# Causal mask of transposed attention scores: from matmuls with the identity to a select of GpSimd on the probabilities

## The chip, the cores and the metric

The kernel runs on one core of a Trainium2 chip. The metric is the device time of one execution in microseconds (us). Engines are named as in the profile: PE (TensorE matmul) with PEld (its weight loads), DVE (VectorE), ACT (ScalarE), POOL (GpSimd) and SP (SyncE, which issues the DMAs).

## What is computed

Sixteen sequences of 256 rows and 256 features go through three attention layers of 16 heads of 16 features each. Layer 0 is causal self-attention, layer 1 attends to a context, followed by a feed-forward block, layer 2 attends to the context under a key mask. Each ends in a layernorm. The part that the change touches is the causal mask of layer 0:

```python
energy = jnp.einsum('bhsk,bhtk->bhst', Q, K)
lengths = jnp.sum(energy[:, :, 0, :] != 0, axis=-1)
energy = jnp.where(cols[None, None, None, :] >= lengths[:, :, None, None], -jnp.inf, energy)
if causal:
    energy = jnp.where(cols[None, :] > cols[:, None], -jnp.inf, energy)
score = jax.nn.softmax(energy / jnp.sqrt(jnp.asarray(dk, energy.dtype)), axis=-1)
out = jnp.einsum('bhst,bhtk->bhsk', score, V) * m
```

## The kernel before

A **unit** is one sequence in one layer. The sequences are taken in four groups of four, and a group's twelve units run in the order layer 0 (four units), layer 1 (four), layer 2 (four); so units 0 to 3, 12 to 15, 24 to 27 and 36 to 39 are the sixteen of layer 0. The first units run ahead of a loop; the loop's body covers twelve units and runs three times, and a copy of it ends the program.

Time is cut into **slots** of sixteen **steps**. In slot s the units are staggered: unit s is projected (q, k, v), unit s-1 has the row maxima of one head per step taken (`maxima`), unit s-2 has one head per step scored, exponentiated and multiplied with the values (`scores`, `values`), four steps late, and unit s-3 gets its output, its residual and its layernorm. `slot_tasks` makes the list of a slot: in each step first `maxima`, then `scores`, then `values` of a group of four heads where one is due, then the step's entries in the table `TASKS`. Every engine walks that same list, takes the parts that are its own, and works in order; semaphores link the engines. So what stands ahead of a piece of work on an engine is the list, not the moment at which its inputs come.

The steps that matter here:

- `scores` (PE, L707 to L713): a head's scores, transposed (keys on partitions, queries along the row), into one of two PSUM tiles `eb`. In layer 0 the first block of keys has 256 queries (L707) and the second the last 128 (L709). After each, PE adds a triangle of -60000 to the diagonal block by a matmul of the identity with the constant `causal` (L708, L710).
- `exponentials` (ACT, L865): from `eb` to `probs`, two tiles of four heads each. Each one counts up `probs_ready`.
- `values` (PE, L729): the four heads of a group times the values, 16 matmul records. Group g is due when head 4g+5 has been scored, two heads behind the group's last; the last group is due in step 5 of the next slot.
- POOL's own work: `low_part` (L463, the low halves of queries and keys), `root` (L481, the inverse deviation `rstd` of a layernorm, from `var_eps`, which DVE makes), `gained` (L493 and L500, gain and bias of the layernorm, two passes over a tile of 128x512), `split` (L470), `masked_context` (L510, `ctxm`, 128x1024).
- DVE's: the maxima (L1008 in layer 0, L1011 in the others), the division by the softmax's sum (L1026, L1029), residual, layernorm (L1039 to L1052), `scaled` (L1077).

Of the kernel before, what the change touches and what calls it, by code (L numbers as in the profile page):

```python
# [32 lines left out]
ALU = mybir.AluOpType  # L33
# [6 lines left out]
BATCH, SEQ, DIM, HEADS = 16, 256, 256, 16  # L40
DK = DIM // HEADS
P = 128
ST = SEQ // P
KT = DIM // P
HT = P // DK
GROUP = 4
# [13 lines left out]
HG = 4  # L60
# [43 lines left out]
def layer_of(u):  # L104
    return u // GROUP % LAYERS
# [6 lines left out]
def nth(u):  # L112

    return u // UNITS * GROUP + seq_of(u) + 1
# [63 lines left out]
def build(nc, x, xT, ctxT, key_rows, key_cols, split_weights, weights, rows, cols, ident_in, ident16_in,  # L178
# [5 lines left out]
    with ExitStack() as ctx:  # L184
# [3 lines left out]
        def sem(name):  # L188
            return ctx.enter_context(nc.semaphore(name))
# [84 lines left out]
        mb_free = sem("mb_free")  # L274
        rowmax_ready = sem("rowmax_ready")
        probs_ready = sem("probs_ready")
        o_taken = sem("o_taken")
        z_ready = sem("z_ready")
        xn_pe = sem("xn_pe")
# [176 lines left out]
        @block.gpsimd  # L456
        def _(pool):
            def steps_of(order):
                def low_part(u, side):

                    first = side == (layer_of(u) == 2)
                    pool.wait_ge(hi_ready, 2 * u + (1 if first else 2))
                    pool.tensor_tensor(hl[u % 2][:, side, 1], qk[u % 2][:, side], hl[u % 2][:, side, 0],  # L463
                                       ALU.subtract).then_inc(lo_ready, 1)

                def split(u, context):

                    dst = ctx_hl[seq_of(u)] if context else x_hl[u % 2]
                    pool.wait_ge(stage_hi, nth_staged(u, context))
                    a = pool.tensor_tensor(dst[:, 1], stage[:], dst[:, 0], ALU.subtract)  # L470
                    if not context:
                        a.then_inc(x_split, 1)
                    pool.drain().then_inc(stage_free, 1)

                def root(u, ffn=False):

                    if layer_of(u) == 2 and seq_of(u):

                        pool.wait_ge(stored, 16 * (nth(u) - 1))
                    pool.wait_ge(var_ready, order.norms[u, ffn])  # L480
                    pool.tensor_tensor(rstd[:], var_eps[:], minus_half[:], ALU.pow).then_inc(rstd_ready, 1)  # L481

                def gained(u, ffn=False):

                    l, c = layer_of(u), seq_of(u)
                    gain, bias = ((LN1_G, LN1_B), (LN3_G, LN3_B) if ffn else (LN2_G, LN2_B), (LNF_G, LNF_B))[l]
                    dst = xn if l == 2 else x_sb[c]
                    pool.wait_ge(xn_pool, order.norms[u, ffn])

                    def by_row(n):  # L490
                        return rows_sb[:, n, :].unsqueeze(1).broadcast_to([P, ST, DIM])

                    pool.tensor_tensor(dst[:], xn[:], by_row(gain), ALU.mult)  # L493
                    feeds_ffn = l == 1 and not ffn
                    if feeds_ffn:

                        pool.tensor_tensor(ffn_bias[:], by_row(FC2_B), mask0[:, c, :].unsqueeze(2).broadcast_to([P, ST, DIM]),
                                           ALU.mult)
                    pool.drain()
                    a = pool.tensor_tensor(dst[:], dst[:], by_row(bias), ALU.add)  # L500
                    if feeds_ffn:
                        pool.drain()
                        a = pool.tensor_tensor(dst[:], dst[:], ffn_bias[:], ALU.add)
                    a.then_inc(out_ready if l == 2 else row_ready, 1)

                def masked_context(u):

                    c = seq_of(u)
                    pool.wait_ge(mrow_ready, nth(u))
                    pool.tensor_tensor(ctxm[:].rearrange("p a k s -> p (a k) s"),  # L510
                                       ctx_hl[c][:].rearrange("p a k s -> p (a k) s"),
                                       mrow[:].unsqueeze(1).broadcast_to([P, 2 * KT, SEQ]),
                                       ALU.mult).then_inc(ctxm_ready, 1)

                return {"split_x": lambda u: split(u, False), "split_context": lambda u: split(u, True),
                        "q_b": lambda u: low_part(u, 0), "k_b": lambda u: low_part(u, 1),
                        "norm": root, "scaled": gained, "mask_row": masked_context,
                        "ffn_norm": lambda u: root(u, True), "ffn_scaled": lambda u: gained(u, True)}


            pool.memset(stack[0][MASK_ROW:STACK_ROWS, 1], 1.0).then_inc(rows_set, 1)
            pool.drain()
            pool.memset(minus_half[:], -0.5)
            steps_of(STEADY)["split_x"](0)
            for n in range(1, VTILES):
                pool.memset(vt[n][:, :, :, DK + 1:VW], 0.0)
            pool.drain()
            for s in range(FILL):
                run(steps_of(STEADY), s, 2 * UNITS)
            pool.wait_ge(rest_in, 16 * REST)  # L530
            with pool.Fori(0, LAST_GROUP):
                for s in range(FILL, FILL + UNITS):
                    run(steps_of(STEADY), s, 2 * UNITS)

                pool.wait_ge(stored, 16 * GROUP)

                pool.drain()
                pool.sem_inc(stage_hi, -2 * GROUP)
                pool.sem_inc(hi_ready, -2 * UNITS)
                pool.sem_inc(var_ready, -NORMS)  # L540
                pool.sem_inc(xn_pool, -NORMS)
                pool.sem_inc(mrow_ready, -GROUP)
                pool.sem_inc(stored, -16 * GROUP)
            for s in range(FILL, FILL + UNITS):
                run(steps_of(LAST), s, UNITS)

            pool.wait_ge(stored, 16 * GROUP)
# [3 lines left out]
        def _(pe):  # L551
            def steps_of(order):
# [144 lines left out]
                def scores(u, h):  # L697

                    n = HEADS * u + h
                    st = stack[u % STACKS]  # L700
                    if h == 0:
                        pe.wait_ge(max_in[u % STACKS], 16 * (u // STACKS + 1))
                    if n >= 2:
                        pe.wait_ge(probs_ready, n - 1)
                    dst = eb[n % 2]
                    if layer_of(u) == 0:
                        pe.matmul(dst[:, 0:SEQ], st[:, 1, h, 0:P], st[:, 0, h, :], start=True, stop=False)  # L707
                        pe.matmul(dst[:, 0:P], ident16[:], causal[:, 1, :], start=False, stop=True)  # L708
                        pe.matmul(dst[:, SEQ:SEQ + P], st[:, 1, h, P:SEQ], st[:, 0, h, P:SEQ], start=True, stop=False)  # L709
                        mm = pe.matmul(dst[:, SEQ:SEQ + P], ident16[:], causal[:, 1, :], start=False, stop=True)  # L710
                    else:
                        for t in range(ST):
                            mm = pe.matmul(dst[:, t * SEQ:(t + 1) * SEQ], st[:, 1, h, t * P:(t + 1) * P],  # L713
                                           st[:, 0, h, :], start=True, stop=True)
                    mm.then_inc(eb_full, 1)

                def values(u, g):

                    pe.wait_ge(probs_ready, HEADS * u + HG * (g + 1))
                    if g == 0:  # L720
                        taken(u, "v")
                    if g % 2 == 0 and u + g:

                        pe.wait_ge(o_taken, 2 * u + g // 2)
                    pr = probs[g % 2]
                    for t in range(ST):
                        lo = P * t if layer_of(u) == 0 else 0
                        for j in range(HG):
                            mm = pe.matmul(po[VW * j:VW * (j + 1), g % 2, lo:SEQ], vt[u % VTILES][:, t, HG * g + j, :],  # L729
                                           pr[:, j, t * SEQ:t * SEQ + SEQ - lo], start=(t == 0), stop=(t == ST - 1))  # L730
                    mm.then_inc(pv_done, 1)
# [62 lines left out]
            with pe.Fori(0, LAST_GROUP):  # L794
# [13 lines left out]
                pe.sem_inc(mb_free, -HEADS * UNITS)  # L808
                pe.sem_inc(rowmax_ready, -GROUP)
                pe.sem_inc(probs_ready, -HEADS * UNITS)  # L810
                pe.sem_inc(o_taken, -2 * UNITS)
                pe.sem_inc(z_ready, -GROUP)
                pe.sem_inc(xn_pe, -INNER)
# [6 lines left out]
        def _(act):  # L820
            def steps_of(order):
# [36 lines left out]
                def exponentials(u, h):  # L858
# [3 lines left out]
                    if h % HG == 0 and turn >= 2:  # L862
                        act.wait_ge(pv_done, turn - 1)
                    cols_used = SEQ + P if layer_of(u) == 0 else ST * SEQ
                    act.activation(probs[g % 2][:, h % HG, 0:cols_used], eb[n % 2][:, 0:cols_used], ACT.Exp,  # L865
                                   scale=SCALE).then_inc(probs_ready, 1)

                def take_o(u, half):
                    act.wait_ge(pv_done, HEADS // HG * u + 2 * (half + 1))
# [316 lines left out]
```

## Time and profile before

| | |
|---|---|
| median of 3 runs | 1197.85 us (1196.93 to 1205.14) |
| the profiled execution | 1204.7 us, of which its span is 1202.9 us |
| mean granted clock of TensorE | 0.952 of full speed |
| busy share of the span | PE 89%, PEld 63%, DVE 71%, ACT 58%, POOL 36% |
| DMA | 62 GB/s mean |

The span runs from the first instruction to the last; the rest of the execution's time lies around it. A busy PE is not PE at its peak, since matmuls are pipelined: a record is as long as its matmul takes from start to end, and the next one starts before that. The pace is read from the starts.

### The profile page before, as it was taken

Reading aid. Unit: us, or ns where it says so; the run is one execution under the profiler, and the core shown is the slowest. Engines: PE = TensorE matmul, PEld = TensorE weight load, DVE = VectorE, ACT = ScalarE, POOL = GpSimd, SP = SyncE. Lnnn points to the kernel's source line nnn. Section 1 sums busy time; section 2 is a strip of 40 time slices with the busy share of each in tenths; the row PEclk is TensorE's granted clock in tenths of the full one; section 3 lists DMA queues with packets and bytes.
Section 4 is the critical chain, followed back from the end, with each engine's and each line's share of the span. In section 5 each row is a group of like instructions: output and inputs, shape, how many; then the busy total and the mean of one; then the engine's idle time right before and its main releaser. Section 6 shows DMA issues by size and latency. Waiting matters only on the chain.

```text
span 1202.9 us, 26500 instructions
## 1 busy us (share of the span) xinstructions
PE 1068.5 (89%) x10112; PEld 755.6 (63%) x10112; DVE 857.0 (71%) x1948; ACT 700.4 (58%) x1400; POOL 433.6 (36%) x377
## 2 busy tenths in 40 slices
PE   3889998999988999999996999999999899999984
PEld 2567656666666766666675766666667676656643
DVE  2667777677766787776774887777777678777762
ACT  2346556666644666666563566666665566666663
POOL 3123434434232443444231343344332344344422
PEclk7789889999998999999998999999999899999999
DMA  7653232224443332233434422332344333223210
GB/s 150 154 86 50 50 58 45 37 46 80 81 76 62 69 57 38 36 54 52 83 81 74 75 51 41 50 55 45 60 94 79 66 70 54 38 39 52 47 25 20
DMA packets 82382, 74.63 MB, mean 62 GB/s; under 512 B 11668, under 2 KB 82116, under 8 KB 82116
## 3 DMA queue, kind: packets, MB, share of 16 engines
q1 hardware_dynamic: 82248, 72.83, 34.2%
q8 instruction: 86, 1.41, 0.6%
q14 instruction: 48, 0.39, 0.1%
HBM read 17.54 MB, written 4.20 MB: 18 GB/s over the span
## 4 chain that ended last, share of the span: by engine, by line
PE 50%; DVE 28%; DVEq 7%; issue 6%; ACT 3%; DMA 2%; SPq 1%; POOL 1%; PEld 1%; ACTq 1%; PEldq 0%; POOLq 0%
PE pj L572 12%; DVE rowmax L1011 11%; PE po L729 9%; PE pj L580 6%; DVEq L941 6%; PE mb L681 5%; PE eb L713 4%; PE pj L739 3%; DVE xn L1077 3%; DVE y L1039 2%; DVE keep L974 2%; DVE blockmax L1008 2%; DVE stats L1047 2%; DMA stack<-len_bias 2%; PE mb L677 1%
## 5 line engine op out<-in xcount | busy, mean ns | idle before, releaser
L865 ACT ACTIVATE probs<-eb 128x512 f32<-128x512 f32 (+1 forms) x768 | 418.7, 563 | 353.2 <-PE eb L713 181.5
L1011 DVE TENSOR_REDUCE rowmax<-mb 128x2 f16<-128x512 f32 x512 | 339.1, 691 | 105.4 <-PE mb L681 96.1
L681 PE MATMUL mb<-stack 65*128 65x256 f16 x1024 | 201.0, 278 | 28.9 <-DVE rowmax L1011 26.0
L463 POOL TENSOR_TENSOR hl<-qk,hl 128x512 f16<-128x512 f32 x96 | 113.7, 1184 | 267.1 <-ACTq L849 266.9
L1008 DVE TENSOR_REDUCE blockmax<-mb 128x3 f16<-128x384 f32 x256 | 138.3, 554 | 88.5 <-PE mb L678 84.5
L729 PE MATMUL po<-probs,vt 128*32 128x256 f32 x3072 | 200.2, 380 | 1.0 <-ACT probs L865 1.0
L713 PE MATMUL eb<-stack 66*128 66x256 f16 x1024 | 197.0, 274 | 4.0 <-ACT probs L865 1.9
L681 PEld LDWEIGHTS mb<-stack 65*128 65x128 f16 x1024 | 84.0, 98 | 106.6 <-DVE rowmax L1011 70.0
L481 POOL TENSOR_TENSOR rstd<-var_eps,minus_half 128x2 f32<-128x2 f32 x64 | 44.9, 702 | 293.2 <-DVE var_eps L1052 293.1
L729 PEld LDWEIGHTS po<-probs,vt 128*32 128x32 f32 x3072 | 82.2, 112 | 72.1 <-issue 32.5
L713 PEld LDWEIGHTS eb<-stack 66*128 66x128 f16 x1024 | 95.6, 98 | 25.1 <-ACT probs L865 11.3
L572 PE MATMUL pj<-xT,w_sb 128*128 128x256 f32 x384 | 99.5, 396 | 0.0
L675 PE MATMUL mb<-stack 65*128 65x128 f16 x256 | 59.0, 231 | 39.6 <-issue 17.5
L493 POOL TENSOR_TENSOR x<-xn,rows_sb 128x512 f32<-128x512 f32 x48 | 61.0, 1271 | 53.1 <-DVEq L1081 53.1
L572 PEld LDWEIGHTS pj<-xT,w_sb 128*128 128x128 f32 x384 | 71.1, 199 | 9.8
L677 PE MATMUL mb<-stack 65*128 65x256 f16 x256 | 73.2, 286 | 0.0
L707 PE MATMUL eb<-stack 66*128 66x256 f16 x256 | 72.6, 284 | 0.0
L675 PEld LDWEIGHTS mb<-stack 65*128 65x128 f16 x256 | 25.5, 100 | 68.2 <-issue 36.1
L870 ACT COPY oT<-po 128x512 f32<-128x512 f32 x96 | 56.5, 588 | 18.5 <-PE po L729 18.5
L510 POOL TENSOR_TENSOR ctxm<-ctx_hl,mrow 128x1024 f16<-128x1024 f16 x16 | 34.2, 2139 | 90.0 <-ACTq L883 90.0
L580 PE MATMUL pj<-x_hl,w_hl 128*128 128x256 f16 x384 | 58.8, 296 | 8.1 <-DVE w_hl L1104 8.1
L500 POOL TENSOR_TENSOR x<-x,rows_sb 128x512 f32<-128x512 f32 x48 | 61.6, 1283 | 6.8
(105 smaller groups left out, 1909.4 us busy)
## 6 DMA issues: line engine op xcount, KB each, us to landing
stack<-hl SPq DMA_DIRECT2D x384, 128.0 KB, 4.2
stage<-in_xT SPq DMA_DIRECT2D x16, 256.0 KB, 3.5
x<-in_x SPq DMA_DIRECT2D x16, 256.0 KB, 2.8
stage<-in_ctxT SPq DMA_DIRECT2D x16, 256.0 KB, 3.1
out_y<-xn SPq DMA_DIRECT2D x16, 256.0 KB, 2.2
rows_sb<-in_rows SPq DMA_DIRECT2D x1, 1408.0 KB, 8.3
w_sb<-in_weights SPq DMA_DIRECT2D x1, 1280.0 KB, 11.6
stack<-negmax SPq DMA_DIRECT2D x48, 8.0 KB, 1.8
```

The lines of the kernel that those rows point to most:

```text
L463: pool.tensor_tensor(hl[u % 2][:, side, 1], qk[u % 2][:, side], hl[u % 2][:, side, 0], ALU.subtract).then_inc(lo_ready, 1)
L572: mm = pe.matmul(dst, lhs(k), rhs(k), start=(k == 0), stop=(k == KT - 1))
L580: mm = pe.matmul(dst, lhs(a, k), rhs(b, k), start=(n == 0), stop=(n == len(order_of_parts) - 1))
L675: pe.matmul(dst[:, 0:P], st[rws, 0, h, 0:P], st[rws, 1, h, 0:P], start=True, stop=False)
L677: pe.matmul(dst[:, P:3 * P], st[rws, 0, h, P:SEQ], st[rws, 1, h, :], start=True, stop=False)
L681: mm = pe.matmul(dst[:, t * SEQ:(t + 1) * SEQ], st[rws, 0, h, t * P:(t + 1) * P], st[rws, 1, h, :], start=True, stop=True)
L707: pe.matmul(dst[:, 0:SEQ], st[:, 1, h, 0:P], st[:, 0, h, :], start=True, stop=False)
L713: mm = pe.matmul(dst[:, t * SEQ:(t + 1) * SEQ], st[:, 1, h, t * P:(t + 1) * P], st[:, 0, h, :], start=True, stop=True)
L729: mm = pe.matmul(po[VW * j:VW * (j + 1), g % 2, lo:SEQ], vt[u % VTILES][:, t, HG * g + j, :], pr[:, j, t * SEQ:t * SEQ + SEQ - lo], start= ...
L865: act.activation(probs[g % 2][:, h % HG, 0:cols_used], eb[n % 2][:, 0:cols_used], ACT.Exp, scale=SCALE).then_inc(probs_ready, 1)
L1008: dve.tensor_reduce(blocks[:, h, :], src[:, 0:3 * P].rearrange("p (b t) -> p b t", b=3), AX_X, ALU.max).then_inc(mb_free, 1)
L1011: dve.tensor_reduce(most[:, :, h], src[:].rearrange("p (t k) -> p t k", t=ST), AX_X, ALU.max).then_inc(mb_free, 1)
```

## The change

The two matmuls with the identity go from `scores` in layer 0. ACT follows each exponential of an odd head with a drain that counts up a new semaphore, `exp_done`. POOL gets a new step under the name `scores`: for each odd head of a layer-0 unit it waits for `exp_done` and sets the masked half of the diagonal blocks of the two last heads in `probs` to zero, by one `affine_select` in place over 128 x 2 x 2 x 128 values, and counts up `causal_ready`. PE's `values` waits in layer 0 for `causal_ready` in place of `probs_ready`. There are 8 selects in a unit and 128 in all; 512 matmuls go, with their weight loads.

```diff
+                def causal_probs(u, h):
+
+                    if layer_of(u) or h % 2 == 0:
+                        return
+                    g = h // HG
+                    tile = probs[g % 2][:, h % HG - 1:h % HG + 1].rearrange("p h (t q) -> p h t q", t=ST)[:, :, :, 0:P]
+                    pool.wait_ge(exp_done, HEADS // 2 * (nth(u) - 1) + (h + 1) // 2)
+                    pool.affine_select(tile, tile, pattern=[[0, 2], [0, ST], [1, P]], compare_op=ALU.is_ge, fill=0.0,
+                                       base=0, channel_multiplier=-1).then_inc(causal_ready, 1)
...
-                        "norm": root, "scaled": gained, "mask_row": masked_context,
+                        "norm": root, "scaled": gained, "mask_row": masked_context, "scores": causal_probs,
...
-                        pe.matmul(dst[:, 0:SEQ], st[:, 1, h, 0:P], st[:, 0, h, :], start=True, stop=False)
-                        pe.matmul(dst[:, 0:P], ident16[:], causal[:, 1, :], start=False, stop=True)
-                        pe.matmul(dst[:, SEQ:SEQ + P], st[:, 1, h, P:SEQ], st[:, 0, h, P:SEQ], start=True, stop=False)
-                        mm = pe.matmul(dst[:, SEQ:SEQ + P], ident16[:], causal[:, 1, :], start=False, stop=True)
+                        pe.matmul(dst[:, 0:SEQ], st[:, 1, h, 0:P], st[:, 0, h, :], start=True, stop=True)
+                        mm = pe.matmul(dst[:, SEQ:SEQ + P], st[:, 1, h, P:SEQ], st[:, 0, h, P:SEQ], start=True, stop=True)
...
-                    pe.wait_ge(probs_ready, HEADS * u + HG * (g + 1))
+                    if layer_of(u) == 0:
+                        pe.wait_ge(causal_ready, HEADS // 2 * (nth(u) - 1) + HG // 2 * (g + 1))
+                    else:
+                        pe.wait_ge(probs_ready, HEADS * u + HG * (g + 1))
...
+                    if layer_of(u) == 0 and h % 2:
+                        act.drain().then_inc(exp_done, 1)
```

POOL's queue in a slot in which a layer-0 unit is scored and the layer-0 unit ahead of it gets its layernorm, from one `split` of the context to the next, before:

```order
L470 TENSOR_TENSOR ctx_hl<-stage,ctx_hl 128x512 [waits stage_hi]
L510 TENSOR_TENSOR ctxm<-ctx_hl,mrow 128x1024 [waits mrow_ready]
L463 TENSOR_TENSOR hl<-qk,hl 128x512 [waits hi_ready] x2
L481 TENSOR_TENSOR rstd<-var_eps,minus_half 128x2 [waits var_ready]
L493 TENSOR_TENSOR x<-xn,rows_sb 128x512 [waits xn_pool]
L500 TENSOR_TENSOR x<-x,rows_sb 128x512
L470 TENSOR_TENSOR ctx_hl<-stage,ctx_hl 128x512 [waits stage_hi]
```

The same stretch of POOL's queue after the change:

```order
L472 TENSOR_TENSOR ctx_hl<-stage,ctx_hl 128x512 [waits stage_hi]
L515 AFFINE_SELECT probs<-probs 128x4x128 [waits exp_done] x2
L522 TENSOR_TENSOR ctxm<-ctx_hl,mrow 128x1024 [waits mrow_ready]
L515 AFFINE_SELECT probs<-probs 128x4x128 [waits exp_done]
L465 TENSOR_TENSOR hl<-qk,hl 128x512 [waits hi_ready]
L515 AFFINE_SELECT probs<-probs 128x4x128 [waits exp_done] x2
L465 TENSOR_TENSOR hl<-qk,hl 128x512 [waits hi_ready]
L483 TENSOR_TENSOR rstd<-var_eps,minus_half 128x2 [waits var_ready]
L515 AFFINE_SELECT probs<-probs 128x4x128 [waits exp_done]
L495 TENSOR_TENSOR x<-xn,rows_sb 128x512 [waits xn_pool]
L502 TENSOR_TENSOR x<-x,rows_sb 128x512
L515 AFFINE_SELECT probs<-probs 128x4x128 [waits exp_done] x2
L472 TENSOR_TENSOR ctx_hl<-stage,ctx_hl 128x512 [waits stage_hi]
```

Eight selects stand among the six old instructions, in the order of heads 11, 13, 15 of one unit and 1, 3, 5, 7, 9 of the next; the one of heads 6 and 7 stands behind the two passes of the layernorm, the one of heads 14 and 15 behind `ctxm`.

PE's queue at the second group of values of a layer-0 unit (heads 4 to 7, due once head 9 is scored), before:

```order
L707 MATMUL eb<-stack 128x256 [waits probs_ready]
L708 MATMUL eb<-causal,ident 128x128
L709 MATMUL eb<-stack 128x128
L710 MATMUL eb<-causal,ident 128x128
L729 MATMUL po<-probs,vt 32x256 [waits probs_ready]
L729 MATMUL po<-probs,vt 32x256 x3
L729 MATMUL po<-probs,vt 32x128 x4
```

The same place after the change:

```order
L720 MATMUL eb<-stack 128x256 [waits probs_ready]
L721 MATMUL eb<-stack 128x128
L743 MATMUL po<-probs,vt 32x256 [waits causal_ready]
L743 MATMUL po<-probs,vt 32x256 x3
L743 MATMUL po<-probs,vt 32x128 x4
```

Two of the four matmuls of a head's scores are gone, and the values wait for POOL where they waited for ACT.

## Rows read from the trace of the kernel before

**Rows 1.** Page: busy time of PE and PEld; the chain that ended last, by engine.

```profile
PE 1068.5 (89%) x10112; PEld 755.6 (63%) x10112; DVE 857.0 (71%) x1948; ACT 700.4 (58%) x1400; POOL 433.6 (36%) x377
...
PE 50%; DVE 28%; DVEq 7%; issue 6%; ACT 3%; DMA 2%; SPq 1%; POOL 1%; PEld 1%; ACTq 1%; PEldq 0%; POOLq 0%
```

**Rows 2.** Timeline, PE, unit 14: start, length, engine, line, operation, [idle before <-releaser].

```profile
395.25 0.86 PE L729 MATMUL po<-probs,vt 128*32 128x256 f32 x16
...
404.87 0.22 PE L710 MATMUL eb<-causal,ident 128*128 128x128 f16 x1
404.93 0.22 PE L675 MATMUL mb<-stack 65*128 65x128 f16 x1
...
406.17 0.86 PE L729 MATMUL po<-probs,vt 128*32 128x256 f32 x16
...
416.34 0.86 PE L729 MATMUL po<-probs,vt 128*32 128x256 f32 x16
```

**Rows 3.** Timeline, POOL, the slot in which unit 14 is scored.

```profile
400.79 1.16 POOL L463 TENSOR_TENSOR hl<-qk,hl 128x512 f16<-128x512 f32 x1 [3.65 <-ACTq L849]
402.85 0.70 POOL L481 TENSOR_TENSOR rstd<-var_eps,minus_half 128x2 f32<-128x2 f32 x1 [0.90 <-DVE var_eps L1052]
404.46 1.26 POOL L493 TENSOR_TENSOR x<-xn,rows_sb 128x512 f32<-128x512 f32 x1 [0.91 <-DVEq L1081]
405.87 1.28 POOL L500 TENSOR_TENSOR x<-x,rows_sb 128x512 f32<-128x512 f32 x1
...
413.84 2.14 POOL L510 TENSOR_TENSOR ctxm<-ctx_hl,mrow 128x1024 f16<-128x1024 f16 x1 [4.42 <-ACTq L883]
```

**Rows 4.** Timeline, ACT, the same slot.

```profile
400.08 0.59 ACT L842 ACTIVATE hl<-pj 128x512 f16<-128x512 f32 x1
400.92 0.87 ACT L865 ACTIVATE probs<-eb 128x384 f32<-128x384 f32 x2 [0.24 <-PE eb L710]
...
405.13 0.49 ACT L865 ACTIVATE probs<-eb 128x384 f32<-128x384 f32 x1 [1.39 <-PE eb L710]
```

**Rows 5.** Timeline, DVE, the same slot.

```profile
397.93 0.26 DVE L1026 RECIPROCAL rden<-pj 128x16 f32<-128x16 f32 x1 [0.17 <-PE pj L739]
...
403.61 0.73 DVE L1077 TENSOR_SCALAR xn<-y,meanvar,rstd 128x256 f32<-128x256 f32 x2
...
407.48 2.23 DVE L1008 TENSOR_REDUCE blockmax<-mb 128x3 f16<-128x384 f32 x4
```

**Rows 6.** Groups by line, POOL: busy us, mean ns of one, idle time before.

```profile
L463 POOL TENSOR_TENSOR hl<-qk,hl 128x512 f16<-128x512 f32 x96 | 113.7, 1184 | 267.1 <-ACTq L849 266.9 <-issue 0.2
L493 POOL TENSOR_TENSOR x<-xn,rows_sb 128x512 f32<-128x512 f32 x48 | 61.0, 1271 | 53.1 <-DVEq L1081 53.1
...
L526 POOL MEMSET vt<- 128x480 f32 x3 | 1.4, 500 | 0.2 <-issue 0.2
```

**Rows 7.** Timeline, POOL and PE, the slot in which unit 15 is scored.

```profile
427.43 1.28 POOL L500 TENSOR_TENSOR x<-x,rows_sb 128x512 f32<-128x512 f32 x1
...
427.39 0.86 PE L729 MATMUL po<-probs,vt 128*32 128x256 f32 x16
...
429.77 0.39 PE L681 MATMUL mb<-stack 65*128 65x256 f16 x2 [0.94 <-DVE rowmax L1011]
```

**Rows 8.** Windows, PE: stretch, length, PE busy (records), granted clock, DMA share, GB/s.

```profile
47.20:49.70 2.50, 0.00 (x0) 1.00 0.67 100
50.10:56.90 6.80, 6.68 (x43) 0.50 0.01 2
...
717.80:718.80 1.00, 0.05 (x2) 1.00 0.00 0
719.00:728.00 9.00, 8.99 (x98) 1.00 0.01 4
```

**Rows 9.** Timeline, PE, a head's scores at the lower clock.

```profile
72.83 0.31 PE L709 MATMUL eb<-stack 66*128 66x128 f16 x1
72.93 0.31 PE L710 MATMUL eb<-causal,ident 128*128 128x128 f16 x1
```

More of the change, by code:

```diff
@@ L276, in build @@
         probs_ready = sem("probs_ready")
+        causal_ready = sem("causal_ready")
+        exp_done = sem("exp_done")
         o_taken = sem("o_taken")
@@ L542, in _ @@
                 pool.sem_inc(mrow_ready, -GROUP)
+                pool.sem_inc(exp_done, -HEADS // 2 * GROUP)
                 pool.sem_inc(stored, -16 * GROUP)
@@ L810, in _ @@
                 pe.sem_inc(probs_ready, -HEADS * UNITS)
+                pe.sem_inc(causal_ready, -HEADS // 2 * GROUP)
                 pe.sem_inc(o_taken, -2 * UNITS)
```

## The prediction

> **What bounds the kernel now.** I began with the busy shares and the chain of work that ended last [rows 1]: PE is busy for 89% of the span, half of the chain lies on PE and 28% on DVE, POOL has 1%. Then I read the slots in which layer 0 is scored, one after the other on PE's timeline. There PE hardly waits: one matmul starts behind the other from one group of values (395.25) to the next but one (406.17) [rows 2], so a matmul less is a matmul's pace earlier. Third, POOL's timeline of the same slot, since the change puts a link on POOL into the chain [rows 3]: what matters is not that POOL idles for 64% of the span but what stands ahead of each new instruction in its queue. Fourth, for the pace of things that could follow from a stall, the granted clock [rows 8].
>
> **What is removed.** The start of a 128-column matmul of the scores and that of the next instruction lie 0.06 us apart at 2.4 GHz (404.87 to 404.93) [rows 2], 0.10 at 1.2 GHz (72.83 to 72.93) [rows 9]. Their weight loads hide behind the matmul ahead. So the 512 matmuls are worth at most 512 x 0.06 = 31 us, or 1.9 us in each of 16 units. That is the whole gain, and it counts only where PE itself sets the pace.
>
> **What a select costs.** No row shows one. Below it, the nearest row is a memset of 128x480 values, which only writes, at 0.50 us; above, a pass with two inputs over 128x512 at 1.18 to 1.27 us [rows 6]. The select reads and writes 512 values in a row of a partition with one input, so it should lie between; I take the middle, 0.85 us, and keep 0.53 (the memset's pace for 512) and 1.27 as ends. The Trainium skill, page "GPSIMD Engine Reference", section "Performance versus the Vector engine", gives 769 ns for a 512-element loop at its best case, and says in its section "When to use GPSIMD" that elementwise work belongs on VectorE; no row here shows a one-input loop, and with 769 ns each of the links below would be 0.08 us shorter, some 2 us in the sum.
>
> **What a select adds to the path.** Signals are short: POOL's low part starts 0.12 us behind the end of ACT's copy with its drain (400.67 to 400.79) [rows 3, 4], and DVE starts 0.06 behind POOL's `rstd` (403.55 to 403.61) [rows 3, 5]. From the end of an odd head's exponential to PE's values that makes 0.12 + 0.85 + 0.06 = 1.03 us if POOL is free. Today's values begin in unit 14 0.55 us after the exponential of head 7 has ended (405.13 + 0.49 = 405.62, and 406.17) [rows 2, 4] (in most other groups the distance is longer), so a free POOL would cost PE a few tenths now and then. But POOL isn't free where it matters.
>
> **The link that decides** is the select of heads 6 and 7, which the list puts behind the two passes of the layernorm of the unit ahead. In unit 14's slot the second pass ends at 405.87 + 1.28 = 407.15 [rows 3]. A gap between two instructions of POOL of 0.1 (0.15 was seen with a drain between, 405.72 to 405.87), the select and the signal give 407.15 + 0.1 + 0.85 + 0.06 = 408.16. Can this end come sooner, since PE has less to do? The chain to it starts at the last values of the unit ahead (395.25), goes over the output's transposes to DVE (397.93), stays on DVE for division, residual and norm until `xn` (403.61 to 404.34) [rows 5], and DVE is filled in this stretch with its own work; PE's saving reaches it with the one head between the values and the transposes, 0.12 us. So the values of heads 4 to 7 start at about 408.0 in place of 406.17: **1.85 us later**, where PE without the wait would be there earlier by up to 8 heads x 0.12 = 0.9. PE idles there for 2.2 to 2.7 us, and what is queued behind the wait on PE is everything: the next maxima, so DVE, and the next scores, so ACT. Some of it is given back: DVE is late in this stretch (four reductions back to back from 407.48 to 409.71) [rows 5], and PE waits for them today; I take 0.35 off, **+1.5 us**. Unit 13 reads the same within 0.1 (four slots of each kind in the span, one per group). In unit 15's slot the pass ends at 427.43 + 1.28 = 428.71, so the values start at 429.7 against 427.39, but a wait of 0.94 for DVE follows today (429.77) and is swallowed [rows 7]: **+1.3**. From there to the last values of the same unit PE saves 8 heads x 0.12 = 0.9, but the select of heads 14 and 15 stands behind `ctxm`, which ends at 413.84 + 2.14 = 415.98 [rows 3]; gap, select and signal make 417.0 against 416.34 [rows 2]. `ctxm` hangs on PE's steps and comes some 0.6 earlier with them, so this half of the slot comes out even. The first layer-0 unit of a group has no layernorm of layer 0 ahead of it and keeps its gain: 1.9, less 0.4 for the small waits, **-1.5**.
>
> Sum for a group of four: -1.5 + 1.5 + 1.5 + 1.3 = +2.8; for four groups **+11 us**.
>
> **The clock.** Where PE idled for 2.5 us at 2.4 GHz, the granted clock of the next 6.8 us was 0.50, that is 1.2 GHz [rows 8]; after an idle of nearly 1 us (717.8) the next 9 us stayed at 1.00 [rows 8]. A stall of 2.2 to 2.7 us is nearer to the first. 6.8 us at half speed are 3.4 us of PE's work given away, and it falls where PE sets the pace. I price a stall between 0 and 3.4 and take the middle, 1.7, for the two such stalls of a group (unit 15's has a dip of its own already): 8 x 1.7 = **+14 us**.
>
> **What costs nothing.** ACT's 128 drains: behind such a drain ACT went on within 0.25 us (400.67 to 400.92) [rows 4], 8 x 0.25 = 2 us of a slot of 21 (395.25 to 416.34) [rows 2], where ACT is busy for 58% over the span [rows 1]; if that cover went, at the copy of the output ahead of the transposes, it would cost about 0.1 us a slot. The select of heads 4 and 5 fits between `rstd` (ends 403.55) and the layernorm's first pass (404.46) [rows 3] if it takes no more than 0.85; each tenth above that moves the pass, too. The low parts and the DMAs that SP issues behind them follow selects, too; the one at 400.79 comes after 3.65 us in which POOL idled [rows 3], so a select of 0.85 ahead of it is done before its input comes.
>
> **The rivals.**
> *Hidden:* the selects end before PE asks, and all 31 us are won: 1204.7 - 31 = 1174, or 1167 on the median's scale. For it: POOL idles for most of the span. Against: in 12 of 16 units the layernorm's pass would have to end at 404.8 instead of 407.15.
> *Even:* the waits are there, but PE keeps its clock and DVE gives back 0.75 us more in each of the 12 slots: 11 - 9 = +2, some 1200. For it: the idle of 1 us that left the clock alone, and DVE's lateness.
> *POOL becomes the bound:* a select takes over 1.5 us. POOL's old work in the slot is two low parts at 1.16, `rstd` 0.70, the layernorm's passes 2.54, `ctxm` 2.14 [rows 3] and a `split`, in shape like a low part: 8.9 us. Eight selects fill the rest of a slot of 21 us from 1.5 us on. At `ctxm`'s 2.14 us [rows 3] the link at the layernorm would be 1.29 longer twice, since the select of heads 4 and 5 pushes the pass as well, and the one at `ctxm` once: 3.9 x 12 = 47 us on top of 25, so 1204.7 + 72, scaled 1270.
>
> **How the numbers follow.** The forecast: 1204.7 + 11 + 14 = 1230 on the scale of the profiled execution, times 1197.85 / 1204.7 = **1223 us**. Its own range: a select of 0.53 takes off 8 us (0.32 at two links in 12 slots), one of 1.27 adds 15 (0.42 at two links and as much at the pushed pass); the clock takes off or adds 14: 1201 to 1252. Chances: forecast 0.55, even 0.20, hidden 0.13, POOL as the bound 0.12. The range that should hold 8 times in 10 goes from 1180 to 1272: it leaves out most of the hidden case and a part of POOL's. A measurement of this kernel tells about 1% from no change. Faster by over 1% (under 1186): the hidden case, and a partly hidden one, 0.15; within 1% (1186 to 1210): even and the lower end of the forecast, 0.20; slower: 0.65.
>
> **What would show it.** PE's L743 should head the waits by POOL's select, with its long ones (about 2.5 us) three times in a group, at the second values of the second, third and fourth layer-0 unit, right behind the layernorm's second pass on POOL; smaller ones at the last values behind `ctxm`. The granted clock should read 0.50 behind several of the long ones. A select should read 0.53 to 1.27 us. The first layer-0 unit of a group should take less time than before. Wrong would be: no idle of PE ahead of L743 (the hidden case), or POOL busy without gaps through the slot.

## The result

The changed kernel took 1251.46 us in the median (1245.32 to 1254.42, four runs) against 1197.39: a ratio of 1.041 with an interval of 1.0359 to 1.0461. It is **slower**, by 49 us by the ratio (43 to 55) and 54 by the medians. Ratios here leave out executions in the chip's slower state, while a median given beside one counts them. The profiled execution has a span of 1247.4 us, 44.5 more than before, at a mean granted clock of 0.930 against 0.952.

The page's busy times and the chain's shares by engine, which answer to [rows 1]:

```profile
PE 1071.5 (86%) x9600; PEld 735.3 (59%) x9600; DVE 882.5 (71%) x1948; ACT 701.5 (56%) x1400; POOL 516.0 (41%) x505
...
PE 45%; DVE 26%; DVEq 7%; issue 6%; POOL 4%; ACT 4%; DMA 2%; SPq 1%; POOLq 1%; ACTq 1%; PEld 0%; PEldq 0%
```

PE runs 512 matmuls less and is busy for 3 us more, since more of them run at the lower clock. DVE does the same 1948 instructions and is busy for 25 us more. POOL has gone from 1% of the chain to 4%.

POOL's timeline of the slot in which unit 14 is scored, which answers to [rows 3]:

```profile
413.40 0.71 POOL L483 TENSOR_TENSOR rstd<-var_eps,minus_half 128x2 f32<-128x2 f32 x1 [0.94 <-DVE var_eps L1069]
414.07 0.64 POOL L515 TENSOR_SCALAR_AFFINE_SELECT probs<-probs 128x512 f32<-128x512 f32 x1
415.31 1.27 POOL L495 TENSOR_TENSOR x<-xn,rows_sb 128x512 f32<-128x512 f32 x1 [0.60 <-DVEq L1098]
416.80 1.26 POOL L502 TENSOR_TENSOR x<-x,rows_sb 128x512 f32<-128x512 f32 x1 [0.23 <-issue]
418.02 1.33 POOL L515 TENSOR_SCALAR_AFFINE_SELECT probs<-probs 128x512 f32<-128x512 f32 x2
...
428.07 2.13 POOL L522 TENSOR_TENSOR ctxm<-ctx_hl,mrow 128x1024 f16<-128x1024 f16 x1 [1.94 <-ACTq L900]
430.57 0.64 POOL L515 TENSOR_SCALAR_AFFINE_SELECT probs<-probs 128x512 f32<-128x512 f32 x1 [0.37 <-ACTq L883]
```

The select of heads 6 and 7 is the first of the two at 418.02, right behind the layernorm's second pass. The last row is the select of heads 14 and 15: it waits for ACT, not for `ctxm`. On DVE the two instructions that make `xn` for the layernorm's first pass run beside the select at 414.07; they took 0.73 us before [rows 5]:

```profile
414.16 1.01 DVE L1094 TENSOR_SCALAR xn<-y,meanvar,rstd 128x256 f32<-128x256 f32 x2
```

PE's timeline of the same slot, which answers to [rows 2]: the last values of unit 13, the last scores ahead of the second values of unit 14, and these values.

```profile
405.62 0.86 PE L743 MATMUL po<-probs,vt 128*32 128x256 f32 x16
...
416.33 0.22 PE L721 MATMUL eb<-stack 66*128 66x128 f16 x1
418.76 0.86 PE L743 MATMUL po<-probs,vt 128*32 128x256 f32 x16 [2.21 <-POOL probs L515]
```

PE has nothing to do from 416.55 to 418.76. There are twelve such waits in the span, 2.05 to 2.58 us of idle each (2.3 to 2.8 from the start of PE's last instruction), always at the second values of the second, third and fourth layer-0 unit of a group. The waits in total (us, times, longest), PE's matmuls and its weight loads:

```profile
PEld po L743 <- POOL probs L515: 31.4, 22, 2.8
PE po L743 <- POOL probs L515: 26.4, 13, 2.6
```

The windows of the wait and of the stretch behind it, which answer to [rows 8] (length, PE busy and records, granted clock):

```profile
416.40:418.70 2.30, 0.15 (x2) 1.00 0.00 0
418.80:421.00 2.20, 2.20 (x28) 0.80 0.05 11
421.00:431.80 10.80, 10.29 (x61) 0.57 0.09 26
```

Behind this wait PE works for some 10 us at 1.2 GHz. The others differ: of the twelve stretches of 10 us behind the waits six have a granted clock of 0.50 to 0.57, five of 0.66 or 0.83, and one of 1.00. In the whole span it spent 177 us at 1.2 GHz, 117 before. And the select itself, from the groups by line:

```profile
L515 POOL TENSOR_SCALAR_AFFINE_SELECT probs<-probs 128x512 f32<-128x512 f32 x128 | 83.8, 658 | 105.6 <-ACTq L883 101.8 <-POOLq L556 3.1 <-issue 0.7
```

It took 0.66 us. The Trainium skill ("GPSIMD Engine Reference", section "Performance versus the Vector engine") has 769 ns for a loop over 512 elements as the best case; the 658 ns measured here lie under that, and the measurement decides.

Where the time comes in, by the starts of the second and the last values of a unit:

| unit | second values before, after | difference | last values before, after | difference |
|---|---|---|---|---|
| 11 | | | 339.06, 348.38 | +9.3 |
| 12 | 351.37, 360.22 | +8.9 | 373.55, 378.64 | +5.1 |
| 13 | 384.20, 392.07 | +7.9 | 395.25, 405.62 | +10.4 |
| 14 | 406.17, 418.76 | +12.6 | 416.34, 431.83 | +15.5 |
| 15 | 427.39, 445.23 | +17.8 | 438.92, 458.86 | +19.9 |
| 16 (layer 1) | | | 460.06, 483.24 | +23.2 |

The first layer-0 unit gains 4.2 us. Each of the three others loses 2.2 to 2.8 up to its second values and 2.1 to 2.9 more up to its last ones, and 3.2 come behind the last. In layers 1 and 2 the difference then hardly moves (+21.4 at the last values of unit 23).

### The profile page after: what moved, and what is told of

Same layout as the page of the kernel before. It is cut to its first block, busy times and chain, and to the rows that moved or that the text cites. A ratio compares the mean times of both kernels' runs of the same rounds, so it can differ in the third digit from the quotient of the medians.

```text
span 1247.4 us, 25739 instructions
## 1 busy us (share of the span) xinstructions
PE 1071.5 (86%) x9600; PEld 735.3 (59%) x9600; DVE 882.5 (71%) x1948; ACT 701.5 (56%) x1400; POOL 516.0 (41%) x505
## 4 chain that ended last, share of the span: by engine, by line
PE 45%; DVE 26%; DVEq 7%; issue 6%; POOL 4%; ACT 4%; DMA 2%; SPq 1%; POOLq 1%; ACTq 1%; PEld 0%; PEldq 0%
PE pj L585 12%; DVE rowmax L1028 10%; PE po L743 8%; DVEq L958 6%; PE mb L694 5%; PE pj L593 5%; PE eb L724 4%; PE pj L753 3%; DVE xn L1094 2%; DVE y L1056 2%; DVE stats L1064 2%; DVE blockmax L1025 2%; DMA stack<-len_bias 2%; ACT probs L880 2%; POOL rstd L483 2%
## 5 line engine op out<-in xcount | busy, mean ns | idle before, releaser
L694 PE MATMUL mb<-stack 65*128 65x256 f16 x1024 | 209.7, 288 | 28.6 <-DVE rowmax L1028 25.2
L743 PE MATMUL po<-probs,vt 128*32 128x256 f32 x3072 | 203.9, 386 | 27.6 <-POOL probs L515 26.4
L724 PE MATMUL eb<-stack 66*128 66x256 f16 x1024 | 198.7, 276 | 4.4 <-ACT probs L880 2.5
L694 PEld LDWEIGHTS mb<-stack 65*128 65x128 f16 x1024 | 87.0, 101 | 109.3 <-DVE rowmax L1028 71.4
L515 POOL TENSOR_SCALAR_AFFINE_SELECT probs<-probs 128x512 f32<-128x512 f32 x128 | 83.8, 658 | 105.6 <-ACTq L883 101.8
L585 PE MATMUL pj<-xT,w_sb 128*128 128x256 f32 x384 | 106.8, 418 | 0.0
L585 PEld LDWEIGHTS pj<-xT,w_sb 128*128 128x128 f32 x384 | 75.0, 210 | 11.3
L720 PE MATMUL eb<-stack 66*128 66x256 f16 x256 | 77.9, 304 | 1.6 <-ACT probs L880 1.5
L688 PEld LDWEIGHTS mb<-stack 65*128 65x128 f16 x256 | 25.8, 101 | 83.9 <-issue 35.0
L690 PE MATMUL mb<-stack 65*128 65x256 f16 x256 | 73.8, 288 | 0.0
L1094 DVE TENSOR_SCALAR xn<-y,meanvar,rstd 128x256 f32<-128x256 f32 x128 | 63.2, 534 | 5.2 <-POOL rstd L483 5.2
```

The costliest lines, as they stand in the source:

```text
L515: pool.affine_select(tile, tile, pattern=[[0, 2], [0, ST], [1, P]], compare_op=ALU.is_ge, fill=0.0, base=0, channel_multiplier=-1).then_in ...
L585: mm = pe.matmul(dst, lhs(k), rhs(k), start=(k == 0), stop=(k == KT - 1))
L688: pe.matmul(dst[:, 0:P], st[rws, 0, h, 0:P], st[rws, 1, h, 0:P], start=True, stop=False)
L694: mm = pe.matmul(dst[:, t * SEQ:(t + 1) * SEQ], st[rws, 0, h, t * P:(t + 1) * P], st[rws, 1, h, :], start=True, stop=True)
L1094: a = dve.tensor_scalar(xn[:, t, :], y[:, t, :], meanvar[:, t, 0:1], rstd[:, t:t + 1], ALU.subtract, ALU.mult)
```

## The experiments

The first four ask what of the loss is the wait, what is the rest of the change, and what the removed matmuls are worth. Beside them the kernel before ran again: 1200.25 us with the first four, 1199.77 with the next four, 1197.66 with the small operation. Ratios are to these.

**The layernorm behind the select.** POOL alone walks the slot's list with `scaled` moved:

```diff
+        def norm_later(tasks):
+
+            late = [t for t in tasks if t[0] == "scaled" and layer_of(t[1][0]) < 2]
...
+                if t[0] == "scores" and t[1][1] == 7:
+                    out += late
```

> The changed kernel with one move in POOL's queue: the layernorm's two passes of the unit ahead stand behind the select of heads 6 and 7 instead of ahead of it. Queue theory (the loss comes from 12 waits of 2.3 to 2.8 us at the second values of three units of a group, and the clock falls because of them): no wait over 1 us at the values, the granted clock back at 0.95, and the gain of the 512 matmuls is left, 1165 to 1190 us. Rival, clock by load (PE does a quarter less in a layer-0 head, so its clock falls without any stall): the clock stays at 0.93 and the time over 1215. Rival, POOL itself (its writes slow DVE, ACT's drains slow ACT): over 1200 with the clock back.

Measured: 1209.04 us, ratio 1.0052 (1.0015 to 1.0089), granted clock 0.952, 117 us at 1.2 GHz as before. The longest idle of PE ahead of the values that POOL ended is 0.53 us. So the twelve waits and the lower clock hang on the place of that select in the queue, and clock by load falls. But the 31 us didn't come back: about 20 us lie between this and the upper end that I gave, and the time is over 1200 with the clock back, as the rival "POOL itself" said.

**Neither select nor wait.**

```diff
-                    if layer_of(u) == 0 and h % 2:
-                        act.drain().then_inc(exp_done, 1)
...
-                        "norm": root, "scaled": gained, "mask_row": masked_context, "scores": causal_probs,
+                        "norm": root, "scaled": gained, "mask_row": masked_context,
```

> The changed kernel without its selects, its drains and its wait: the values wait for the exponentials as before, and the probabilities of layer 0 stay unmasked (this part of the computation is left out). It shows what the 512 matmuls are worth alone. Queue theory: 31 us less than before at most, 1165 to 1182 us, granted clock 0.95 or more. Rival, clock by load: the clock at 0.93 and the time at 1195 or over.

Measured: 1184.1 us in the median of four executions (1175.6, 1180.5, 1187.7 and 1217.4), ratio 0.9879 (0.9806 to 0.9952), clock 0.967. The 512 matmuls are worth 15 us by the ratio, with an interval of 6 to 23; the two profiled executions (spans 1202.9 and 1173.8) differ by 29, but one, of 1204.7 us, lies at the upper end of its kernel's executions (1195.8 to 1205.1) and the other is the fastest of its own. The median lies 2 us above the range that I gave; without the execution of 1217.4 it is 1180.5, inside the range.

**Selects that nobody waits for.**

```diff
-                    pool.affine_select(tile, tile, pattern=[[0, 2], [0, ST], [1, P]], compare_op=ALU.is_ge, fill=0.0,
+                    pool.affine_select(dst, src, pattern=[[0, 2], [0, ST], [1, P]], compare_op=ALU.is_ge, fill=0.0,
...
-                    if layer_of(u) == 0:
-                        pe.wait_ge(causal_ready, HEADS // 2 * (nth(u) - 1) + HG // 2 * (g + 1))
-                    else:
-                        pe.wait_ge(probs_ready, HEADS * u + HG * (g + 1))
+                    pe.wait_ge(probs_ready, HEADS * u + HG * (g + 1))
```

> The changed kernel with the 128 selects and the 128 drains at their places in the queues, but on a tile of their own that nobody reads, and the values wait for the exponentials; the probabilities of layer 0 stay unmasked (this part of the computation is left out). It has all of the change's work and no wait for it. Queue theory: within 1% of the kernel with neither select nor wait. Rival, POOL itself: 15 us or more above that kernel.

Measured: 1208.53 us, ratio 1.0086 (1.0055 to 1.0118): 24 us above the kernel without them, and level with the one that moves the layernorm. The queue theory missed this: POOL's work costs 2% without any wait for it.

**The matmuls back.** The changed kernel, with L708 and L710 of before put back.

> The changed kernel with the 512 matmuls with the identity back in place; the selects and the wait stay. Queue theory: the chain over POOL sets the slots as in the changed kernel, so the time is that of the changed kernel or up to 20 us above, 1248 to 1272. Rival, clock by load: PE's load is that of before, so the clock is back at 0.95 and the time is below 1235.

Measured: 1250.29 us, ratio 1.0445 (1.0387 to 1.0504), clock 0.936. With the wait in place the 512 matmuls are worth nothing that can be told from zero. The clock is low with the old load, too, so it isn't the missing work that lowers it.

The other five ask what the 24 us are, what the clock costs, and for a version that is better than both.

**Drains alone.** Selects and wait are left out as above; the drain stays, without its count:

```diff
-                        act.drain().then_inc(exp_done, 1)
+                        act.drain()
```

> The changed kernel without selects and without the wait, but with ACT's 128 drains; the probabilities of layer 0 stay unmasked (this part of the computation is left out). The selects on a tile of their own took 1208.5, neither drains nor selects 1184.1. Port theory (what costs besides the wait is that GpSimd's work holds up DVE's instructions on SBUF tiles): within 6 us of 1184. Rival, drains: the drains make exponentials late, 1195 or more.

Measured: 1186.3 us, ratio 0.9885 (0.9834 to 0.9937). The drains cost nothing that can be seen.

**Selects aside, no drains.** Against the selects that nobody waits for:

```diff
-                        act.drain().then_inc(exp_done, 1)
+                        act.sem_inc(exp_done, 1)
```

> The selects on a tile of their own, released by a count that ACT makes behind the exponential without a drain; nobody waits for them and the probabilities of layer 0 stay unmasked (this part of the computation is left out). Port theory: the same as with the drains, 1202 to 1212, with DVE's instructions on SBUF tiles as long as there. Rival, drains: back to 1184 to 1192.

Measured: 1213.36 us, ratio 1.011 (1.0074 to 1.0145). The median is 1 us over my range, and on the side away from the rival. The cost stays with the selects.

**A small operation in the select's place.** Against the selects that nobody waits for, with their drains:

```diff
-                    pool.affine_select(dst, src, pattern=[[0, 2], [0, ST], [1, P]], compare_op=ALU.is_ge, fill=0.0,
-                                       base=0, channel_multiplier=-1).then_inc(causal_ready, 1)
+                    pool.tensor_tensor(aside[1 + h // 2 % 2][:], aside[0][:], minus_half[:], ALU.pow).then_inc(causal_ready, 1)
```

> As the selects on a tile of their own, with drains and without PE's wait, but in place of each select GpSimd runs a power of a tile of 128x2 values, which took 0.70 us where the layernorm uses it (a select took 0.66): GpSimd is busy for as long, at the same places of its queue, and touches hardly any SBUF; the probabilities of layer 0 stay unmasked (this part of the computation is left out). The kernel with drains alone took 1186.3, the one with selects on a tile of their own 1208.5. Port theory (the cost is in DVE's instructions, held up while GpSimd streams a tile from and to SBUF): 1184 to 1194, DVE busy 855 to 860. Rival, GpSimd's own lateness (low parts, norms and the DMAs behind them start later): 1202 to 1212.

Measured: 1181.76 us, ratio 0.9875 (0.9803 to 0.9947), with 0.72 us for each of the 128 powers. That is 2 us under the range of the port theory, on the side away from the rival. The busy times of this kernel:

```profile
PE 1031.8 (87%) x9600; PEld 714.1 (61%) x9600; DVE 854.4 (72%) x1948; ACT 701.5 (59%) x1400; POOL 524.5 (44%) x506
```

and those of the selects that nobody waits for, with drains, which differ from it in that operation alone:

```profile
PE 1054.1 (87%) x9600; PEld 723.1 (60%) x9600; DVE 869.8 (72%) x1948; ACT 702.4 (58%) x1400; POOL 517.6 (43%) x506
```

POOL is busy for no less time with the small operation, at the same places of its queue. DVE is busy for 854.4 us in the one and 869.8 in the other, with the same instructions (882.0 in the kernel without drains). So it isn't POOL's lateness: it is the select's work on 128x512 values in SBUF, and DVE pays. Which instructions pay is seen in the groups by line, here a row of 256 and DVE's two-element `mask` (busy us, mean ns, idle before). With the small operation:

```profile
L993 DVE TENSOR_SCALAR len_bias<-iota,length 16x256 f16<-16x256 f32 x32 | 10.7, 334 | 0.0
L972 DVE TENSOR_SCALAR mask<-absmax 128x2 f32<-128x2 f32 x32 | 9.0, 281 | 2.5
```

With the selects that nobody waits for:

```profile
L996 DVE TENSOR_SCALAR len_bias<-iota,length 16x256 f16<-16x256 f32 x32 | 15.2, 476 | 0.0
L975 DVE TENSOR_SCALAR mask<-absmax 128x2 f32<-128x2 f32 x32 | 9.7, 304 | 2.5
```

The row takes 0.33 us at all its 32 places in the one. In the other it takes 0.71 at twelve of them, three in each group of four sequences, and each of the twelve runs beside a select. One of them, on DVE:

```profile
428.86 0.71 DVE L996 TENSOR_SCALAR len_bias<-iota,length 16x256 f16<-16x256 f32 x1
```

and POOL at that time:

```profile
428.74 1.33 POOL L520 TENSOR_SCALAR_AFFINE_SELECT aside<-aside 128x512 f32<-128x512 f32 x2
```

The reductions from PSUM (0.55 and 0.69 us) have the same means in both kernels, and so does the reduction from SBUF to `absmax` (0.68): not every instruction of DVE pays.

DVE's extra 15 us can't be the whole price, even if all of them lay on the path. The kernel without drains has 12 us more of them and a median only 5 us higher. PE ran for 130 us at 1.2 GHz with the selects that nobody waits for and for 91 with the small operation, so the clock has a share in the 24 us, too; how large it is, and how it falls behind DVE's delays, no run separates. By the starts of the last values in the profiled executions, the price lies in the second to fourth layer-0 units: against before, the four first units gain 14.8 us with the small operation and 8.6 with the selects, the twelve others gain 6.4 and lose 16.6.

The longest delay is next to an old instruction of POOL, in the kernel with the layernorm behind the select. DVE:

```profile
384.48 1.90 DVE L984 TENSOR_SCALAR mask<-absmax 128x2 f32<-128x2 f32 x1
386.30 0.55 DVE L1038 TENSOR_REDUCE blockmax<-mb 128x3 f16<-128x384 f32 x1
```

POOL at the same time:

```profile
384.22 2.14 POOL L535 TENSOR_TENSOR ctxm<-ctx_hl,mrow 128x1024 f16<-128x1024 f16 x1 [0.92 <-ACTq L913]
```

The operation on two values, whose median is 0.17 us in this kernel, stands from 384.48 to 386.38, until `ctxm` is through at 386.36. Four such delays beside `ctxm` make 6.9 of the 27 us that DVE is busier in the kernel without drains. The reduction from PSUM behind it takes 0.55 as ever, beside a select that starts at 386.31. The Trainium skill ("GPSIMD Engine Reference", section "Specifications") says that GpSimd's SBUF interfaces are shared with VectorE and that instructions of VectorE collide there that work in a two-port mode or read two SBUF inputs; the traces agree that the delayed instructions of DVE (0.71 us for 0.33, 1.90 for 0.17) work on SBUF tiles, and no run here shows in which mode they ran.

**The wait filled with work.**

```diff
+                    if layer_of(u) == 0 and g == 1 and seq_of(u):
+                        for _ in range(36):
+                            pe.matmul(po[:, 1, 0:P], ident16[:], causal[:, 1, :], start=True, stop=True)
```

> The changed kernel with 36 matmuls of the identity more ahead of PE's wait at the second values of the second, third and fourth layer-0 unit of a group, into the half tile of po that the values overwrite: some 2 us of PE work in the 2.3 to 2.8 us in which it idles. The chain over GpSimd is as long as before, only PE isn't idle. Clock theory (the idle makes the clock fall, and the fall costs as much as the idle): time at 1.2 GHz back from 177 us to about 120, and 20 to 30 us less than the changed kernel, 1220 to 1232. Rival, no clock cost (the clock falls where PE would wait anyway): 1245 to 1255.

Measured: 1227.95 us, ratio 1.0242 (1.0195 to 1.029), clock 0.953, 116 us at 1.2 GHz. PE's timeline at the second values of unit 14 in this kernel:

```profile
408.75 2.17 PE L732 MATMUL po<-causal,ident 128*128 128x128 f16 x36
411.13 0.86 PE L746 MATMUL po<-probs,vt 128*32 128x256 f32 x16 [0.20 <-POOL probs L515]
```

The values still come only when POOL has selected, but PE works until then, and 432 matmuls that do nothing make the kernel 20 us faster (1.041 less 1.024 of 1198). The starts of the values show where. From the last values of a unit to the second values of the next it is 13.39 us on average over the twelve places, in the changed kernel and in this one (10.89 before). From there to the unit's last values it is 12.83 in the changed kernel, 11.16 in this one and 11.03 before. So the wait stays as long, and what the fill gives back is the stretch behind it: the price of the clock behind the idle.

**Selects in the first units only.**

```diff
+def by_select(u):
+    return layer_of(u) == 0 and seq_of(u) == 0
...
-                    if layer_of(u) or h % 2 == 0:
+                    if not by_select(u) or h % 2 == 0:
...
-                    if layer_of(u) == 0:
+                    if layer_of(u) == 0 and not by_select(u):
```

> Selects only in the first layer-0 unit of each group of four, where no layernorm of layer 0 stands ahead of them in GpSimd's queue; the other twelve keep the matmuls with the identity. In the changed kernel these units ended 0.2, 4.2, 3.5 and 2.3 us earlier than before, relative to their start. Queue theory: 6 to 12 us less than before, a ratio of 0.990 to 0.995. Rival, port (GpSimd's selects take back in DVE what PE saves): no difference, 0.998 to 1.004.

Measured: 1191.15 us against 1199.77, ratio **0.9912** (0.9879 to 0.9944): faster than both kernels, by 0.6 to 1.2%, with the part of the change that has no long work of POOL ahead of it. With 32 selects DVE is busy for 859 us, 2 more than before. These four units are also where the removal pays: by the starts of the last values they gain 10 to 15 us in the profiled executions of the three kernels without selects, and the other twelve gain 4 to 14. Those twelve read a gain of 7 in this kernel, too, which leaves them as before, so little of it is the removal's.

## Why the prediction came out as it did

Slower was forecast, at 1223 us, and the time lies in the range, at about twice the loss of the point. It lies 0.5 us inside the upper end of the forecast's own range (1201 to 1252), and that is luck: that end was reached with a select of 1.27 us, and with the 0.66 measured the same sum gives some 1218. Read as ratios to before, one run after another, the runs give the loss in four parts: without the matmuls 0.988, with the drains 0.9885, with the selects 1.009, with the wait 1.041. That is -15, +1, +24 and +39 us, and the fill takes 20 of them back. The clock has a share in the last two: PE ran for 102 us at 1.2 GHz with the drains, 130 with the selects, 177 with the wait and 116 with the fill.

Along the terms of the prediction's sum, by the starts of the values in the two profiled executions: the four first units gained 10 us, where 6 were taken. The twelve stretches up to the second values, with the wait at their end, lost 30, where 17 were taken. The twelve stretches behind them lost 22, where the clock was priced at 14 and the rest as even.

- *What the matmuls are worth.* At most 31 us, it said, and none of it where PE doesn't set the pace. As a bound this is right: 15 us were measured with nothing in the way (interval 6 to 23), nothing that can be told with the wait in place. **The reading that PE sets the pace in unit 14's slot went too far**: its stretch from 395.25 to 406.17, 10.92 us, takes 10.49 without select and wait and 10.71 with the small operation, a gain of 0.2 to 0.4 where up to 0.9 had been priced.
- *What a select costs.* 0.85 was taken, 0.66 measured, within the bounds.
- *The link at the layernorm.* The place and the units stood in the prediction: 12 waits. **Its size was too small.** From the last values of unit 13 to the second of unit 14 it is 13.14 us in place of 10.92: 2.2 later, where 1.85 was worked out and 0.35 taken off for a lateness of DVE that would be given back. That give-back is not to be seen, nor the 0.94 that unit 15 was to swallow. The second pass also ends 12.44 us behind those last values in place of 11.90, where it was to come 0.12 sooner; DVE's two instructions for `xn` ahead of it take 1.01 us beside the select of heads 4 and 5 (414.07), and took 0.73. That the select fits in front of the pass was right for POOL's queue, and not for DVE. Moving the select took the waits away, which shows the link.
- *"This half of the slot comes out even."* It doesn't in the changed kernel: from the second values to the last the three units lost 2.1 to 2.9 us. The select of heads 14 and 15 wasn't it: it was through at 431.21, and the values began at 431.83. With the waits filled the half is within 0.13 us of before on average, with DVE as busy (881.4 us), so the loss belongs to the clock.
- *The clock.* The mechanism was right, its price 20 us where 14 were taken; the fill shows it. 60 us more at 1.2 GHz would be 30 us of PE's work, and not all of it was on the path.
- *"What costs nothing."* **This list lacked the largest thing that it should have weighed**: it priced ACT's drains (measured: nothing) and POOL's queue, and took DVE's speed as given while POOL streams tiles. The two runs that differ in that alone, the selects aside with drains and the small operation, lie 27 us apart (1208.5 and 1181.8; 25 by the ratios).
- *The first units.* -1.5 was taken; in the profile unit 12 gained 4.2, of which a part is the clock (13.7 us of this unit ran at 1.2 GHz before and 6.8 after), and selects in these units alone made the kernel 9 us faster.

Of the rivals, hidden selects, the even case and POOL as the bound (a select of over 1.5 us) are out. How the 24 us of the selects divide between DVE's delays and the clock stays open.

## What to carry to other kernels

An engine with 64% of idle time is no free place for a link of the critical chain: look at what stands ahead of the new instruction in its queue at the moment when it is waited for. Work moved to GpSimd on SBUF tiles can be paid a second time by DVE's instructions on SBUF, so count both engines; here that was more than the gain (24 us against 15), except in the four first units. And a wait of 2 us on PE cost about twice its length here (2.5 us ahead of the values and 1.8 behind them on average), since the clock fell behind it, so a fix of the order, or even filler, is worth more than the idle suggests.

## What the runs showed of the hardware

An operation of DVE on 128x2 values in SBUF (median 0.17 us) stood for 1.90 us, until GpSimd's pass over 128x1024 had ended; an operation on 16x256 values took 0.71 beside a select that nobody waits for, and 0.33 elsewhere in that kernel; reductions from PSUM kept their 0.55. A power on 128x2 values keeps GpSimd busy for 0.72 us, longer than a select over 128x512, and costs DVE nothing (854.4 us, and 854.9 with drains alone). An affine select over 128x512 f32 values took 0.63 to 0.93 us. A drain behind every second exponential of layer 0 on ACT cost nothing measurable. Of twelve idles of PE of 2.05 to 2.58 us eleven were followed by a granted clock of 0.50 to 0.83 over the next 10 us (0.57 from 421.0 to 431.8); with matmuls in these waits PE spent 61 us less at 1.2 GHz.
